# Row maxima by half batch and a shorter lag of the feed-forward stages in a 96-step software pipeline

## The chip, the cores and the metric

The kernel runs on one core of one Trainium2 chip. The metric is the device time of one execution in microseconds; smaller is better.

## The reference

The input `x` has 8 batches of 256 rows of 512 values, `ctx` 8 batches of 256 rows of 128 values. Cut to what matters:

```python
x = x + attention(layernorm(x), ctx, ctx)      # 32 query heads of 16, 8 key/value heads, softmax over 256 keys
h = quantize_activations(layernorm(x))         # blocks of 32 share a power-of-two scale
gate, up = h @ q(w_gate).T, h @ q(w_up).T      # 512 -> 2048, weights quantized in blocks of 32
x = x + quantize_activations(silu(gate) * up) @ q(w_down).T
```

All three weight matrices (2048x512) are quantized on the chip too.

## The kernel before

The program is one software pipeline written out by hand. Every engine runs the same loop `for s in range(FIRST, LAST)` and does, in step `s`, one piece of every stage whose lag fits: a stage with lag `LAG` works on unit `s - LAG`. The order inside a step is the order of the lines, engine by engine, and semaphores tie the engines together. A unit of attention is one key/value head of one batch (4 query heads): 64 units, 8 steps to a batch. A unit of the feed-forward part (FFN) is 512 of the 2048 inner columns of one tile of 128 rows: 4 steps to a tile, 64 units. Besides, 24 chunks of weights are normalized, rounded and transposed in the first 24 steps and the three after them.

The stages, with their lags before the change (`LAG_EXP` is 10):

- Layernorm of batch b: statistics, normalization, transposes of q and ctx in three groups ("q groups", each with three rounds between ScalarE and TensorE), a store to `q_scratch` in DRAM and reloads in head order: the first half of the query heads and the keys ("LOW", 12 transfers), later the other half ("HIGH", 6 transfers). SyncE issues all of these in one queue.
- Row maxima, lag 0: TensorE `max_scores` (L803), VectorE `row_max` (L630), four pairs a step.
- When all 8 units of a batch have their maxima: GpSimd splits the negated maxima into three bf16 terms (`LAG_NEG` 8), TensorE transposes them (`LAG_M` 9, "the M step"), ScalarE copies them to `mT` and issues three DMAs (L523) that lay them into rows 96 to 98 of `qT`.
- Scores with the maxima subtracted, lag 10: TensorE `exp_scores` (L821), ScalarE `exps` (L493). One step later `values` (L871), and ScalarE `attended`. After each half batch the outputs are transposed, divided and added to `x` (`LAG_OT`, two per step, lines L639, L643, L474).
- Second layernorm of a tile, lag 20 (`LAG_LN2`); in the step after it the normed tile is scaled (GpSimd `y8`, L416), clipped (VectorE `y8c`, L755), scaled back (GpSimd `yq`, L457); in the step after that TensorE transposes it (L915) and ScalarE copies it to `hT` (L578).
- FFN, lag 23: gate matmuls (L885), tanh (L543), VectorE `gth` (L736), up matmuls (L894), `u` (L750); a step later block maxima, `u8` on GpSimd (L411), `u8c` on VectorE (L741), `uq` on GpSimd (L452); another step later the transposes and the down matmuls (L927), and once in four steps the output row tile (L705).

The three PSUM banks `scores0..2` are passed round between `exp` and `max` units in program order: `exp0, max0, exp1, max1, ...`. So the third `max` unit of a step takes the bank of the second `exp` unit, and TensorE waits until ScalarE has read it. The FFN's scratch lies in the tile `ffn` over the buffers of the weight chunks; VectorE therefore waits for `w_placed` before the first second layernorm. At the start VectorE sets `va` to zero and three pieces of `kT` to one.

The lines that tie the M step to ScalarE's order, for the step `s`:

```python
exps(s, 0)
... tanh of the gate ...
extra(uses[0])     # M step: copy to mT, then 3 x act.dma_start
q_term(uses[0], 0)
exps(s, 1)
```

Of the kernel before, what the change touches and what calls it, by code (L numbers as in the profile page):

```python
# [37 lines left out]
G = H // KV  # L38
I = 2048
# [29 lines left out]
STEPS = B * KV  # L69
DELAYS = (5, 3)  # L70
# [7 lines left out]
def build(nc, x, ctx, w_gate, w_up, w_down, out):  # L78
    stack = ExitStack()
    with stack:  # L80
# [29 lines left out]
        nres = sb("nres", [P, NC, H], F32)  # L110
        ns = sb("ns", [P, NC, 3, H], BF16)
        mT = sb("mT", [3 * H, S], BF16)
# [7 lines left out]
        ffn = sb("ffn", [P, 5120], F32)  # L120
# [9 lines left out]
        y = part(0, E, F32)  # L130
        th = part(512, IB, F32)
        gth = part(1536, IB, F32)
        u = [part(first, IB, F32) for first in (2048, 4608)]
        y8, y8c, u8, u8c = (part(2560 + 128 * i, 128, F8) for i in range(4))
        yq, uq = (part(3072 + 256 * i, 256, BF16) for i in range(2))
        hT = part(3584, 512, BF16).rearrange("p (t c i) -> p t c i", t=2, c=EC)
# [147 lines left out]
        def extra_uses(s):  # L284

            for group in range(3):
                b = early(s, LAG_QT + group)
                if b is not None:
                    return [("q", 3 * b + group), None]
            b = batch(s, LAG_M)  # L290
            if b is not None:
                return [("m", b), None]
# [36 lines left out]
        def _(sp):  # L329
            sp.dma_start(xr[:, 0], x[0].rearrange("(c p) e -> p c e", p=P)).then_inc(x_loaded[0], 16)  # L330
            for s in range(FIRST, LAST):
                b = early(s, LAG_STATS)
                if b is not None:
                    if b >= 1:

                        sp.wait_ge(q_transposed, 3 * b)
                        sp.wait_ge(va_set, NC * b)
                    sp.dma_start(qc[:, :, E:QW], ctx[b].rearrange("(c p) e -> p c e", p=P)).then_inc(ctx_loaded, 16)
# [6 lines left out]
                b = early(s, LAG_STORE)  # L345
                if b is not None:
# [3 lines left out]
                b = 0 if s == LAG_STORE + DELAYS[0] else batch(s, LAG_LOW) or None  # L350
# [32 lines left out]
        def _(pool):  # L383
# [6 lines left out]
            for m, one, made in ((ident, 1.0, id_one), (identf, 1.0, idf_one), (minus, -1.0, minus_one)):  # L390
                gp.affine_select(out=m[:, :], in_=m[:, :], compare_op=ALU.not_equal, fill=one, base=0,
                                 pattern=[[-1, P]], channel_multiplier=1).then_inc(made, 1)
            pool.wait_ge(va_zero, 1)
# [12 lines left out]
            for s in range(FIRST, LAST):  # L406
                v = stage(s, LAG_FFN + 1)
# [4 lines left out]
                t = tile(s, LAG_LN2 + 1)  # L412
                if t is not None:
                    pool.wait_ge(y_inved, t + 1)
                    pool.wait_ge(y8c_done, t)
                    gp.tensor_tensor(blocks(y8), blocks(y), spread(y_inv[:, :]), ALU.mult, saturate=False).then_inc(y8_done, 1)  # L416
# [20 lines left out]
                b = batch(s, LAG_NEG)  # L437
                if b is not None:
                    pool.wait_ge(max_done, 4 * KV * (b + 1))
                    pool.wait_ge(m_transposed, b)  # L440
                    gp.tensor_copy(ns[:, :, 0, :], nm[:, b % 2]).then_inc(n_one, 1)
                    pool.wait_ge(n_one, b + 1)
                    gp.tensor_tensor(nres[:, :, :], nm[:, b % 2], ns[:, :, 0, :], ALU.subtract).then_inc(n_res, 1)
# [3 lines left out]
                    gp.tensor_tensor(ns[:, :, 2, :], nres[:, :, :], ns[:, :, 1, :], ALU.subtract).then_inc(n_three, 1)  # L447
                v = stage(s, LAG_FFN + 1)
# [4 lines left out]
                t = tile(s, LAG_LN2 + 1)  # L453
                if t is not None:
                    pool.wait_ge(y8c_done, t + 1)
                    pool.wait_ge(h_transposed, t)
                    gp.tensor_tensor(blocks(yq), blocks(y8c), spread(y_exp[:, :]), ALU.mult).then_inc(yq_done, 1)  # L457
# [19 lines left out]
        def _(act):  # L477
# [37 lines left out]
            def extra(use):  # L515

                if use and use[0] == "m":
                    act.wait_ge(m_transposed, use[1] + 1)
                    act.wait_ge(m_loaded, 48 * use[1])
                    sc.activation(mT[:, :], abank_bf[0:3 * H, 0:S], ACT.Copy).then_inc(abank_read, 1)  # L520
                    act.wait_ge(abank_read, a_read[use])
                    for t in range(3):
                        act.dma_start(qT[use[1] % 2][KROWS + t:KROWS + t + 1, :, :], mT[t * H:t * H + H, :]).then_inc(m_loaded, 16)  # L523

            for n in range(3):
                load_weights(n)
            for s in range(FIRST, LAST):
# [41 lines left out]
                if t is not None:  # L569
                    act.wait_ge(l2_shift, t + 1)  # L570
                    act.wait_ge(y8_done, t)
                    sc.activation(y, xr[:, t // NC, t % NC], ACT.Identity, bias=shift2[:, :], scale=rstd2[:, :]).then_inc(l2_done, 1)
                t = tile(s, LAG_HT)
# [5 lines left out]
                exps(s, 3)  # L579
                if in_q(uses):  # L580
                    attended(s)
# [17 lines left out]
        def _(dve):  # L599
            ve = nc.vector  # L600
            ve.memset(va[:, :, :, :, :], 0.0).then_inc(va_zero, 1)
            for i in range(3):
                ve.memset(kT[i][KROWS:MROWS, :, :], 1.0).then_inc(k_ones, 1)
# [15 lines left out]
            def row_max(s, n):  # L619
# [5 lines left out]
                if n == 0 and g % KV == 0 and b >= 2:  # L625
                    dve.wait_ge(n_res, b - 1)
# [66 lines left out]
            for s in range(FIRST, LAST):  # L693
# [22 lines left out]
                if t is not None:  # L716
                    xt = xr[:, t // NC, t % NC]
                    if t == 0:
                        dve.wait_ge(w_placed, NCHUNK)
# [13 lines left out]
                if vg is not None:  # L733
                    dve.wait_ge(th_done, vg + 1)
                    dve.wait_ge(u_done, vg)
                    ve.scalar_tensor_tensor(gth, th, 1.0, gate_ps[:, :], ALU.add, ALU.mult).then_inc(gth_done, 1)  # L736
                v = stage(s, LAG_FFN + 1)
# [13 lines left out]
                t1 = tile(s, LAG_LN2 + 1)  # L751
                if t1 is not None:
                    dve.wait_ge(y8_done, t1 + 1)
                    dve.wait_ge(yq_done, t1)
                    ve.tensor_scalar(y8c, y8, 7.5 / 64, -7.5 / 64, ALU.min, ALU.max, saturate=False).then_inc(y8c_done, 1)  # L755
# [27 lines left out]
        def _(pe):  # L783
# [23 lines left out]
            def exp_scores(s, n):  # L807
# [16 lines left out]
            def extra(use):  # L824
# [15 lines left out]
                if kind == "m":  # L840
                    pe.wait_ge(n_three, i + 1)
                    pe.wait_ge(abank_read, a_read[use] - 1)
                    for c in range(NC):
                        last = te.transpose(abank_bf[0:3 * H, c * P:c * P + P], ns[:, c].rearrange("p t h -> p (t h)"), ident[:, :])
# [30 lines left out]
            for s in range(FIRST, LAST):  # L875
# [34 lines left out]
                t = tile(s, LAG_HT)  # L910
                if t is not None:
# [18 lines left out]
                if in_q(uses):  # L930
                    values(s)
                extra(uses[1])
# [27 lines left out]
```

## Time and profile before

| | |
|---|---|
| Time, median of 3 runs | 610.93 us (609.81 to 611.48) |
| Profiled execution, its own time | 612.38 us |
| Span of the profiled execution | 610.6 us |
| VectorE busy | 523.3 us, 86% |
| TensorE busy | 469.8 us, 77% |
| ScalarE, GpSimd busy | 352.4 us, 322.1 us |
| Mean granted TensorE clock | 0.972 of full speed |

The span runs from the first to the last instruction of the program; the remaining 1.8 us of the profiled execution lie around it. The share of busy time is an average over stages with different limits: the beginning has no FFN, the end has no row maxima.

### The profile page before, as it was taken

The numbers are of one execution on the slowest core, as the hardware profiler recorded it, in microseconds if no ns is written. First come the engines' busy times: TensorE is split into PE (matmuls) and PEld (weight loads), VectorE is DVE, ScalarE is ACT, GpSimd is POOL, SyncE is SP. The second block draws the span as 40 slices with busy tenths as digits, with TensorE's granted clock in tenths as the row PEclk, the third lists the DMA queues.
The fourth block names the chain that finished last, engine by engine and source line by source line (L and its number), as shares of the span: only waits on it lengthen the run. The fifth ranks groups of instructions, "written<-read, shape, count | busy, mean of one in ns | idle before, by whom it ended". The sixth has DMA issues, their size and how long they took to land.

```text
span 610.6 us, 10415 instructions
## 1 busy us (share of the span) xinstructions
PE 469.8 (77%) x3293; PEld 238.8 (39%) x3344; DVE 523.3 (86%) x1020; ACT 352.4 (58%) x641; POOL 322.1 (53%) x364
## 2 busy tenths in 40 slices
PE   0414556467777789998999999899999989987785
PEld 0212333223333345454544545454444544442231
DVE  8995999999857589989989997999999887787763
ACT  1653444258757747765865686566565677643221
POOL 3784665565523055436545653654555466566643
PEclk9999999998889989999999999999999999998877
DMA  5397698821915925295263509226250000000000
GB/s 193 125 189 168 151 168 186 199 75 35 144 32 67 94 60 89 30 132 74 42 77 91 75 14 148 50 24 64 39 67 18 2 23 18 2 19 18 17 18 18
DMA packets 61878, 46.68 MB, mean 76 GB/s; under 512 B 3712, under 2 KB 52608, under 8 KB 61824
## 3 DMA queue, kind: packets, MB, share of 16 engines
q1 hardware_dynamic: 55168, 33.04, 35.2%
q10 hardware_dynamic: 6656, 12.98, 7.1%
q8 instruction: 27, 0.44, 0.4%
q14 instruction: 27, 0.22, 0.2%
HBM read 33.55 MB, written 12.06 MB: 75 GB/s over the span
## 4 chain that ended last, share of the span: by engine, by line
PE 39%; DVE 21%; issue 13%; POOL 9%; ACT 8%; DMA 4%; ACTq 2%; SPq 2%; POOLq 0%; DVEq 0%; another core or an unknown queue 0%
PE abank L871 7%; DVE nm L630 6%; PE wabs L927 6%; PE scores L803 5%; PE scores L821 5%; PE gate_ps L885 5%; PE up_ps L894 5%; DVE wmax L606 3%; DVE ffn L684 3%; POOL ffn L411 2%; ACTq L523 2%; ACT pt L493 2%; ACT qTs L504 2%; DVE ffn L676 2%; POOL ffn L452 2%
## 5 line engine op out<-in xcount | busy, mean ns | idle before, releaser
L630 DVE TENSOR_REDUCE nm<-scores 128x2 f32<-128x512 f32 x256 | 172.5, 681 | 32.7 <-PE scores L803 31.7
L493 ACT ACTIVATE pt<-scores 128x512 f32<-128x512 f32 x256 | 150.5, 595 | 40.2 <-PE scores L821 35.6
L411 POOL TENSOR_TENSOR ffn<-ffn,u_inv 128x512 fp8e4<-128x512 f32 x64 | 67.2, 1049 | 137.0 <-DVE u_inv L616 137.0
L803 PE MATMUL scores<-kT,qT 96*128 96x256 bf16 x512 | 109.7, 304 | 31.9 <-ACT pt L493 24.7
L821 PE MATMUL scores<-qT,kT 99*128 99x512 bf16 x256 | 101.7, 397 | 3.6 <-DVE nm L630 2.2
L803 PEld LDWEIGHTS scores<-kT,qT 96*128 96x128 bf16 x512 | 50.5, 107 | 79.3 <-ACT pt L493 40.0
L452 POOL TENSOR_TENSOR ffn<-ffn,u_exp 128x512 bf16<-128x512 fp8e4 x64 | 67.0, 1048 | 26.7 <-DVE ffn L741 24.3
L420 POOL TENSOR_TENSOR ffn<-ffn,wscale 128x1024 bf16<-128x1024 bf16 x24 | 45.7, 1902 | 58.0 <-DVE ffn L690 58.0
L927 PE MATMUL wabs<-wT,ffn 128*128 128x512 bf16 x239 | 65.9, 391 | 11.5 <-ACT ffn L552 8.0
L871 PE MATMUL abank<-pt,va 128*32 128x256 f32 x1024 | 71.5, 398 | 1.5 <-ACT qTs L504 1.0
L894 PE MATMUL up_ps<-wT,ffn 128*128 128x512 bf16 x243 | 65.2, 388 | 4.5 <-DVE ffn L750 3.8
L885 PE MATMUL gate_ps<-wT,ffn 128*128 128x512 bf16 x239 | 65.1, 392 | 1.7 <-DVE ffn L736 0.8
L543 ACT ACTIVATE ffn<-gate_ps 128x512 f32<-128x512 f32 x64 | 38.2, 597 | 48.9 <-PE gate_ps L885 48.8
L552 ACT ACTIVATE ffn<-wabs 128x512 bf16<-128x512 bf16 x64 | 38.2, 597 | 36.8 <-PE wabs L902 36.8
L534 ACT ACTIVATE wabs<-ffn 128x1024 f32<-128x1024 f32 x24 | 24.7, 1027 | 50.0 <-DVE ffn L684 32.9
L741 DVE TENSOR_SCALAR ffn<-ffn 128x512 fp8e4<-128x512 fp8e4 x64 | 39.6, 619 | 12.1 <-POOL ffn L411 12.1
L736 DVE SCALAR_TENSOR_TENSOR ffn<-ffn,gate_ps 128x512 f32<-128x512 f32 x64 | 43.4, 678 | 4.0 <-ACT ffn L543 3.9
L504 ACT ACTIVATE qTs<-abank 128x512 bf16<-128x512 f32 (+1 forms) x72 | 37.7, 524 | 14.1 <-PE abank L860 11.3
L513 ACT ACTIVATE oT<-abank 128x256 f32<-128x256 f32 x64 | 24.7, 386 | 32.7 <-PE abank L871 32.7
L606 DVE TENSOR_REDUCE u_max<-ffn 128x16 f32<-128x512 f32 x64 | 43.2, 675 | 0.3
L750 DVE TENSOR_TENSOR ffn<-ffn,up_ps 128x512 f32<-128x512 f32 x64 | 43.3, 676 | 0.1
L871 PEld LDWEIGHTS abank<-pt,va 128*32 128x32 f32 x1024 | 27.7, 112 | 30.2 <-issue 15.7
(80 smaller groups left out, 730.0 us busy)
## 6 DMA issues: line engine op xcount, KB each, us to landing
qT<-q_scratch SPq DMA_DIRECT2D x96, 128.0 KB, 5.6
q_scratch<-qTs SPq DMA_DIRECT2D x8, 960.0 KB, 9.0
xr<-in_x SPq DMA_DIRECT2D x8, 512.0 KB, 8.1
out<-xr SPq DMA_DIRECT2D x16, 256.0 KB, 2.1
xr<-in_L_ffn_w_gate ACTq DMA_DIRECT2D x6, 512.0 KB, 4.4
kT<-q_scratch SPq DMA_DIRECT2D x48, 64.0 KB, 6.3
xr<-in_L_ffn_w_up ACTq DMA_DIRECT2D x5, 512.0 KB, 6.7
xr<-in_L_ffn_w_down ACTq DMA_DIRECT2D x5, 512.0 KB, 5.6
```

What stands on the lines that cost most here:

```text
L411: gp.tensor_tensor(blocks(u8), blocks(u[v % 2]), spread(u_inv[:, :]), ALU.mult, saturate=False).then_inc(u8_done, 1)
L452: gp.tensor_tensor(blocks(uq), blocks(u8c), spread(u_exp[v % 2][:, :]), ALU.mult).then_inc(uq_done, 1)
L493: sc.activation(pt[g % 2][:, tc, hp * 512:hp * 512 + 512], s_bank["exp", 4 * g + n][:, :], ACT.Exp, scale=float(D) ** -0.5).then_inc(exp_d ...
L504: sc.activation(qTs[:, term, first:last, :].rearrange("p q s -> p (q s)"), abank[:, 0:(last - first) * S], ACT.Copy).then_inc((q_one, q_tw ...
L606: return ve.tensor_reduce(out_, in_.rearrange("p (n o) -> p n o", o=BLK), AX.X, ALU.max, apply_absolute_value=True)
L630: ve.tensor_reduce(nm[:, b % 2, c, h:h + 2], scores, AX.X, ALU.max, negate=True).then_inc(max_done, 1)
L803: last = te.matmul(s_bank["max", 4 * g + n][:, j * S:j * S + S], qT[b % 2][0:KROWS, G * kv + 2 * hp + j, c * P:c * P + P], kT[b % 3][0:KRO ...
L821: te.matmul(s_bank["exp", 4 * g + n][:, :], kT[b % 3][0:MROWS, kv, tc * P:tc * P + P], qT[b % 2][0:MROWS, h:h + 2, :].rearrange("p h s -> ...
L871: last = te.matmul(abank[32 * j:32 * j + 32, 0:S], va[:, g // KV % 4, tc, g % KV, :], pt[g % 2][:, tc, j * S:j * S + S], start=(tc == 0), ...
L885: last = te.matmul(gate_ps[:, :], hT[:, t % 2, c, :], wT[:, 0, c * I + col:c * I + col + IB], start=(c == 0), stop=(c == EC - 1))
L894: last = te.matmul(up_ps[:, :], hT[:, t % 2, c, :], wT[:, 1, c * I + col:c * I + col + IB], start=(c == 0), stop=(c == EC - 1))
L927: last = te.matmul(down_ps, uT[:, v % 2, j, :], wT[:, 2, c * E:c * E + E], start=(c == 0), stop=(c == IC - 1))
```

## The change

- The row maxima are split, transposed and laid into `qT` by half batch (`half_batch`, 4 units): twice as many M steps, each with half the heads. `LAG_NEG`, `LAG_M`, `LAG_EXP` become 4, 5, 6; everything that hangs on `LAG_EXP` moves with it. M steps then lie at steps 5, 9, 13, ... 65.
- The transposes of the normed tile (`LAG_HT`) move into the step in which it is scaled and clipped, to that step's end on TensorE, and the copy to `hT` on ScalarE behind the step's last exp. In that step `y8` goes ahead of `u8`, `y8c` ahead of `u8c`, `yq` ahead of `uq`. `LAG_FFN` becomes 18.
- The first batch starts one step nearer to step 0 (`DELAYS`), and the program has 96 steps (from -10 to 85) where it had 100 (from -9 to 90). Weight chunks go with steps -10 to 13.
- From the third batch on the three q groups lie two steps apart (`q_group`), and the store follows the last of them.
- `ctx` of batch b + 1 is loaded from ScalarE's queue behind the last q group of batch b; `ctx` of the first batch is loaded at the very start.
- The fills go from VectorE to GpSimd (`va`) and ScalarE (three of `kT`).
- The FFN's scratch for the second layernorm gets room of its own (`ffn` 6144 words); the wait for `w_placed` goes from VectorE to TensorE's first gate.

```diff
-LAG_STORE = -9
-LAG_NEG = 8
-LAG_M = 9
-LAG_EXP = 10
+LAG_NEG = 4
+LAG_M = 5
+LAG_EXP = 6
 LAG_PV = LAG_EXP + 1
-LAG_OT = (LAG_EXP + 6, LAG_EXP + 9)
+LAG_OT = (LAG_EXP + 5, LAG_EXP + 9)
 LAG_LN2 = LAG_EXP + 10
-LAG_HT = LAG_LN2 + 2
-LAG_FFN = LAG_LN2 + 3
+LAG_HT = LAG_LN2 + 1
+LAG_FFN = LAG_LN2 + 2
-DELAYS = (5, 3)
+DELAYS = (4, 3)
...
+        def half_batch(s, lag):
+            k = s - lag
+            return k // 4 if 0 <= k < STEPS and k % 4 == 0 else None
+        def q_group(s):
+            for b in range(B):
+                for group in range(3):
+                    if b < len(DELAYS) and s == LAG_QT + KV * b + DELAYS[b] + group:
+                        return 3 * b + group
+                    if b >= len(DELAYS) and s == LAG_QT + KV * b + 2 * group:
+                        return 3 * b + group
+            return None
...
-                    sc.activation(mT[:, :], abank_bf[0:3 * H, 0:S], ACT.Copy).then_inc(abank_read, 1)
+                    sc.activation(mT[:, :], abank_bf[0:3 * HH, 0:S], ACT.Copy).then_inc(abank_read, 1)
                     act.wait_ge(abank_read, a_read[use])
+                    b, h = use[1] // 2, use[1] % 2 * HH
                     for t in range(3):
-                        act.dma_start(qT[use[1] % 2][KROWS + t:KROWS + t + 1, :, :], mT[t * H:t * H + H, :]).then_inc(m_loaded, 16)
+                        act.dma_start(qT[b % 2][KROWS + t:KROWS + t + 1, h:h + HH, :], mT[t * HH:t * HH + HH, :]).then_inc(m_loaded, 16)
...
+                if term == 2 and last == QW // P and b + 1 < B:
+                    act.wait_ge(q_transposed, 3 * (b + 1))
+                    act.wait_ge(va_set, NC * (b + 1))
+                    act.dma_start(qc[:, :, E:QW], ctx[b + 1].rearrange("(c p) e -> p c e", p=P)).then_inc(ctx_loaded, 16)
...
-            ve.memset(va[:, :, :, :, :], 0.0).then_inc(va_zero, 1)
-            for i in range(3):
-                ve.memset(kT[i][KROWS:MROWS, :, :], 1.0).then_inc(k_ones, 1)
...
                 if vf is not None:
                     t, col = vf // NB, vf % NB * IB
+                    if vf == 0:
+                        pe.wait_ge(w_placed, NCHUNK)
...
-                if n == 0 and kv == 0:
+                if n == 0 and g == 0:
                     pe.wait_ge(k_ones, 3)
-                    pe.wait_ge(m_loaded, 48 * (b + 1))
+                if n == 0 and kv % 4 == 0:
+                    pe.wait_ge(m_loaded, 48 * (g // 4 + 1))
...
-                t = tile(s, LAG_HT)
-                if t is not None:
-                    pe.wait_ge(yq_done, t + 1)
-                    pe.wait_ge(fbank_read, f_read["h", t] - 1)
-                    for j in range(EC):
-                        last = te.transpose(fbank_bf[:, j * P:j * P + P], yq[:, j * P:j * P + P], ident[:, :])
-                    last.then_inc(h_transposed, 1)
                 exp_scores(s, 3)
                 max_scores(s, 3)
                 v = stage(s, LAG_DOWN)
...
                 if in_q(uses):
                     values(s)
+                t = tile(s, LAG_HT)
+                if t is not None:
+                    pe.wait_ge(yq_done, t + 1)
+                    pe.wait_ge(fbank_read, f_read["h", t] - 1)
+                    if t == 0:
+                        pe.wait_ge(w_rounded, NCHUNK)
+                    for j in range(EC):
+                        last = te.transpose(fbank_bf[:, j * P:j * P + P], yq[:, j * P:j * P + P], ident[:, :])
+                    last.then_inc(h_transposed, 1)
                 extra(uses[1])
```

## Rows read from the trace of the kernel before

**Rows 1.** Windows by stage: length, busy us (instructions) of each engine, clock, DMA share, GB/s

```profile
0.00:58.03 58.03, 14.44 (x81) 9.60 (x83) 46.18 (x72) 24.81 (x35) 35.10 (x36) 1.00 0.67 169
58.03:161.66 103.63, 63.85 (x368) 33.19 (x368) 101.51 (x173) 56.52 (x88) 60.51 (x42) 0.98 0.68 134
161.66:207.17 45.51, 35.14 (x276) 16.07 (x279) 30.21 (x55) 31.72 (x61) 12.26 (x19) 0.93 0.55 76
...
270.42:325.08 54.66, 50.35 (x389) 26.96 (x395) 50.70 (x106) 37.77 (x75) 28.75 (x38) 1.00 0.50 79
...
379.80:431.94 52.14, 48.20 (x373) 25.23 (x379) 49.30 (x103) 32.11 (x62) 27.30 (x34) 1.00 0.42 51
...
483.34:540.77 57.43, 53.30 (x395) 25.38 (x402) 43.80 (x95) 39.87 (x77) 35.02 (x44) 1.00 0.05 16
540.77:600.31 59.54, 46.63 (x233) 20.05 (x236) 45.20 (x98) 18.48 (x31) 35.76 (x39) 0.89 0.04 14
600.31:610.60 10.29, 4.01 (x17) 1.31 (x16) 2.15 (x5) 1.19 (x2) 2.60 (x3) 0.69 0.07 25
```

**Rows 2.** Timeline of the start: start, duration, engine, line

```profile
7.75 1.76 DVE L603 MEMSET kT<- 3x2048 bf16 x1 [0.38 <-issue]
9.54 1.22 DVE L606 TENSOR_REDUCE wmax<-xr 128x32 f32<-128x1024 f32 x1
```

**Rows 3.** Line L483, the first three weight loads, issued at 0.73 to 1.77

```profile
L483 ACTq DMA_DIRECT2D xr<-in_L_ffn_w_gate x2: 482/491/500, 0.7 to 1.3; - x2
...
DMA to landing us min/median/max: 5.3/7.7/8.8
```

**Rows 4.** Timeline ahead of step 0, idle time and releaser in brackets

```profile
43.52 0.39 SPq L338 DMA_DIRECT2D qc<-in_ctx  x1
...
52.68 0.31 ACT L595 ACTIVATE va<-qc 128x128 f32<-128x128 f32 x1 [6.98 <-DMA qc<-in_ctx]
...
54.14 1.23 DVE L676 SCALAR_TENSOR_TENSOR ffn<-wabs,ffn 128x1024 f32<-128x1024 f32 x1 [5.52 <-ACT wabs L534]
...
58.03 0.69 DVE L630 TENSOR_REDUCE nm<-scores 128x2 f32<-128x512 f32 x1 [1.41 <-PE scores L803]
```

**Rows 5.** Line L364, the keys' half of the first LOW: issue ns min/median/max, first and last start

```profile
L364 SPq DMA_DIRECT2D kT<-q_scratch x6: 447/448/1673, 36.8 to 43.0; - x6
...
DMA to landing us min/median/max: 3.5/6.5/9.5
```

**Rows 6.** Windows of single steps, 33, 36, 38 and 39, columns as in the first group

```profile
278.76:285.52 6.76, 5.12 (x42) 2.53 (x42) 6.69 (x14) 3.57 (x8) 4.29 (x6) 1.00 0.31 91
...
298.00:305.00 7.00, 6.35 (x49) 3.25 (x49) 6.60 (x17) 6.11 (x13) 4.12 (x6) 1.00 0.00 0
...
312.32:319.34 7.02, 6.46 (x51) 3.53 (x52) 5.11 (x11) 5.00 (x12) 2.14 (x3) 1.00 1.09 109
319.34:325.08 5.74, 5.72 (x45) 2.94 (x45) 5.01 (x10) 3.72 (x8) 2.10 (x2) 1.00 1.11 242
```

**Rows 7.** Timeline of the M step 33

```profile
279.44 1.81 ACTq L523 DMA_DIRECT2D qT<-mT  x3
...
281.30 0.60 ACT L493 ACTIVATE pt<-scores 128x512 f32<-128x512 f32 x1 [1.89 <-PE scores L821]
...
281.95 0.39 PE L803 MATMUL scores<-kT,qT 96*128 96x256 bf16 x2 [1.59 <-ACT pt L493]
```

**Rows 8.** Timeline of the M step 17

```profile
177.38 0.56 PE L803 MATMUL scores<-kT,qT 96*128 96x256 bf16 x2 [1.90 <-ACT pt L493]
```

**Rows 9.** Window right behind that wait, columns as in the first group

```profile
177.50:180.90 3.40, 3.40 (x22) 1.03 (x20) 0.78 (x2) 1.34 (x3) 0.00 (x0) 0.50 0.00 0
```

**Rows 10.** Timeline of step 23 to 24

```profile
214.37 0.39 PE L803 MATMUL scores<-kT,qT 96*128 96x256 bf16 x2 [2.87 <-DMA kT<-q_scratch]
```

**Rows 11.** Groups by line: count, busy us, mean ns of one, idle before

```profile
L643 DVE TENSOR_TENSOR att<-abank,rden 128x256 f32<-128x256 f32 x32 | 13.6, 424 | 1.1
...
L578 ACT ACTIVATE ffn<-wabs 128x512 bf16<-128x512 bf16 x16 | 9.5, 596 | 1.3 <-PE wabs L915 1.3
...
L639 DVE RECIPROCAL rden<-abank 128x16 f32<-128x16 f32 x32 | 8.1, 252 | 7.3 <-PE abank L850 7.3
```

More of the change, by code:

```diff
@@ L38 @@
 G = H // KV
+HH = H // 2
 I = 2048
@@ L128, in part @@
             return v if dt == F32 else v.bitcast(dt)
-        y = part(0, E, F32)
+        y = part(4608, E, F32)
         th = part(512, IB, F32)
         gth = part(1536, IB, F32)
[L133 to L136, printed above, removed]
+        u = [part(first, IB, F32) for first in (2048, 0)]
+        u8, u8c, y8, y8c = (part(first, 128, F8) for first in (2816, 2944, 5120, 5248))
+        uq, yq = (part(first, 256, BF16) for first in (3328, 5376))
+        hT = part(5632, 512, BF16).rearrange("p (t c i) -> p t c i", t=2, c=EC)
         uT = part(4096, 512, BF16).rearrange("p (t c i) -> p t c i", t=2, c=IB // P)
@@ L284, in extra_uses @@
         def extra_uses(s):
[L286 to L292, printed above, removed]
+            i = q_group(s)
+            if i is not None:
+                return [("q", i), None]
+            i = half_batch(s, LAG_M)
+            if i is not None:
+                return [("m", i), None]
             for half in range(2):
@@ L330, in _ @@
             sp.dma_start(xr[:, 0], x[0].rearrange("(c p) e -> p c e", p=P)).then_inc(x_loaded[0], 16)
+            sp.dma_start(qc[:, :, E:QW], ctx[0].rearrange("(c p) e -> p c e", p=P)).then_inc(ctx_loaded, 16)
             for s in range(FIRST, LAST):
[L332 to L338, printed above, removed]
                 b = early(s, LAG_STATS + 1)
@@ L344, in _ @@
                     sp.dma_start(xr[:, b + 1], x[b + 1].rearrange("(c p) e -> p c e", p=P)).then_inc(x_loaded[b + 1], 16)
-                b = early(s, LAG_STORE)
-                if b is not None:
+                i = q_group(s - 1)
+                if i is not None and i % 3 == 2:
+                    b = i // 3
                     sp.wait_ge(abank_read, a_read["q", 3 * b + 2])
@@ L349, in _ @@
                                  qTs[:, :, :, :].rearrange("r t c s -> r (t c) s")).then_inc(q_stored, 16)
-                b = 0 if s == LAG_STORE + DELAYS[0] else batch(s, LAG_LOW) or None
+                b = 0 if q_group(s - 1) == 2 else batch(s, LAG_LOW) or None
                 if b is not None:
@@ L406, in _ @@
             for s in range(FIRST, LAST):
+                t = tile(s, LAG_LN2 + 1)
+                if t is not None:
+                    pool.wait_ge(y_inved, t + 1)
+                    pool.wait_ge(y8c_done, t)
+                    gp.tensor_tensor(blocks(y8), blocks(y), spread(y_inv[:, :]), ALU.mult, saturate=False).then_inc(y8_done, 1)
                 v = stage(s, LAG_FFN + 1)
@@ L447, in _ @@
                     gp.tensor_tensor(ns[:, :, 2, :], nres[:, :, :], ns[:, :, 1, :], ALU.subtract).then_inc(n_three, 1)
+                t = tile(s, LAG_LN2 + 1)
+                if t is not None:
+                    pool.wait_ge(y8c_done, t + 1)
+                    pool.wait_ge(h_transposed, t)
+                    gp.tensor_tensor(blocks(yq), blocks(y8c), spread(y_exp[:, :]), ALU.mult).then_inc(yq_done, 1)
                 v = stage(s, LAG_FFN + 1)
@@ L572, in _ @@
                     sc.activation(y, xr[:, t // NC, t % NC], ACT.Identity, bias=shift2[:, :], scale=rstd2[:, :]).then_inc(l2_done, 1)
+                exps(s, 3)
+                if in_q(uses):
+                    attended(s)
                 t = tile(s, LAG_HT)
@@ L624, in row_max @@
                 b, hp, c = g // KV, n // 2, n % 2
-                if n == 0 and g % KV == 0 and b >= 2:
-                    dve.wait_ge(n_res, b - 1)
+                if n == 0 and g % 4 == 0 and b >= 2:
+                    dve.wait_ge(n_res, 2 * (b - 2) + g % KV // 4 + 1)
                 dve.wait_ge(smax_ready, 4 * g + n + 1)
@@ L736, in _ @@
                     ve.scalar_tensor_tensor(gth, th, 1.0, gate_ps[:, :], ALU.add, ALU.mult).then_inc(gth_done, 1)
+                t1 = tile(s, LAG_LN2 + 1)
+                if t1 is not None:
+                    dve.wait_ge(y8_done, t1 + 1)
+                    dve.wait_ge(yq_done, t1)
+                    ve.tensor_scalar(y8c, y8, 7.5 / 64, -7.5 / 64, ALU.min, ALU.max, saturate=False).then_inc(y8c_done, 1)
                 v = stage(s, LAG_FFN + 1)
@@ L750, in _ @@
                     ve.tensor_tensor(u[vg % 2], gth, up_ps[:, :], ALU.mult).then_inc(u_done, 1)
[L751 to L755, printed above, removed]
                 row_max(s, 3)
@@ L931, in _ @@
                     values(s)
+                t = tile(s, LAG_HT)
+                if t is not None:
+                    pe.wait_ge(yq_done, t + 1)
[5 more added lines that the diff above has]
+                    last.then_inc(h_transposed, 1)
                 extra(uses[1])
```

40 lines of the change are left out of this document (16 added, 24 removed).

## The prediction

> **What bounds the kernel now.** I read the windows by stage first, then single steps, then the timeline where a step was longer than its neighbours. I cut the windows at the first row maximum of a step. Steps -9 to -1 end at 58.0 us, steps 0 to 14 (row maxima beside weight chunks) at 161.7, steps 15 to 22 (maxima and exps, no FFN yet) at 207.2, then come 41 steps with maxima and FFN up to 483.3, ten with exps and FFN, thirteen with FFN alone, and a drain of 10.3 [rows 1]. The reader should see three things there.
>
> First, VectorE is full from 58 to 162 (101.5 of 103.6 us) but has only 30.2 us of work in the 45.5 of steps 15 to 22, and 45.2 in the 59.5 of the FFN-only steps [rows 1]. What the lag of 23 costs are these thin stages at both ends.
>
> Second, in the full stage two engines are the limit at once: a cycle of 8 steps (one batch) takes 54.7 us, with VectorE busy for 50.7 and TensorE for 50.4; in cycles without layernorm work it is 52.1, 49.3 and 48.2 [rows 1]. Which one decides changes from step to step: step 33 is VectorE's (6.69 of 6.76, TensorE 5.12), step 39 is TensorE's (5.72 of 5.74), and step 38 with the third q group and the transposes for `hT` has both waiting (5.11 and 6.46 of 7.02) [rows 6].
>
> Third, the start is held by a late transfer. The second batch's ctx is issued at 43.5 behind the twelve transfers of LOW, holds ScalarE for 6.98 us, through it VectorE for 5.52, and step 0 follows 1.41 late at 58.03 [rows 4].
>
> **The change part by part.** All sums are in the span, 610.6 us.
>
> *Start to step 0.* VectorE's fills end where its first weight maximum starts, at 9.54 [rows 2]; the first weights have landed at 0.73 + 5.3 = 6.0 [rows 3]. With the fills on GpSimd and ScalarE, which have nothing to do before those weights are normalized, the chain starts 3.5 us sooner. ctx goes ahead of LOW, which takes 5.5 and 1.4 away. One more weight chunk lies ahead of step 0: the nine took 58.0 - 9.5 - 5.5 - 1.4 = 41.6, 4.6 each. New step 0: 58.0 - 3.5 - 5.5 - 1.4 + 4.6 = 52.2. Late next would be LOW: its last key transfer started at 43.0 and landed 9.5 later, at 52.5 [rows 5]; 3.5 sooner is 49.0, so it has 3 us left for the extra weight load that now runs beside it. I take 52.2; with LOW as the limit it could be 54.
>
> *Steps 0 to 13.* One step less: 103.6 x 14/15 = 96.7. Into it comes one half batch of attention outputs, two times 0.42 + 0.25 on a full VectorE = 1.3 [rows 11]. exps now begin at step 6 and two M steps (9, 13) fall beside weight copies on ScalarE; ScalarE had 56.5 of 103.6 [rows 1], so I add only 1.5. Sum 99.5.
>
> *Steps 14 to 17* take the place of 15 to 22. At the old mean of 45.5 / 8 = 5.7 they are 22.8; the one M step among the eight, where TensorE waited 1.9 us [rows 8], is now one among four: +2. Sum 24.8, which is 20.7 less. The work of the four lost steps is not lost, it is done in steps that also have FFN.
>
> *Full steps, 18 to 63.* These are 46, not 41. Per cycle of 8:
> - A second M step. Its three DMA issues hold ScalarE for 1.81 us, the second exp of the step starts late, and TensorE's third pair of max matmuls waits 1.59 [rows 7]. In step 33 this cost nothing, since VectorE had the output tile (L705) and `y8c` there and stayed busy [rows 6]. After the change the output tile moves to the steps of the second layernorm, so both M steps meet a light VectorE. With the transposes, +1.9 for the added one.
> - `hT` at the step's end. The copy takes 0.60 [rows 11] and the next gate needs it at once, after only one exp and one max unit (0.39 us for the two max matmuls [rows 7]): I estimate a bubble of 0.5, twice, +1.0. The order of GpSimd's and VectorE's pieces in that step (`y8` before `u8`, and so on) delays `uq` by one tile operation, but the transposes of `uq` come a step later: nothing in full steps.
> - The q groups two steps apart: two of three fall on steps where VectorE has the second layernorm and the output tile. Of the 1.9 that VectorE idles in step 38 [rows 6] I give back 1.5. The store and HIGH move together, a step later than before; ctx, 0.4 of issue on ScalarE, and LOW, sooner than before: no step waits for them, if HIGH lands before the fifth step of its batch. The 2.87 that LOW cost at step 24 [rows 10] is gone, since its wait on the exps comes four steps sooner.
>
> So 54.7 + 1.9 + 1.0 - 1.5 = 56.1 per cycle with q groups; without them I let VectorE's idle 2.8 cover half of the 2.9: 52.1 + 1.5 = 53.6. Steps 18 to 49 are four cycles, 224.4; the other 14 are 93.8; the first FFN step with nothing ahead of it +1: 319.2. The old stage, 207.2 to 483.3, took 276.1. Bounds: everything hidden gives 53.0 and 51.5 (212 + 90 + 1 = 303); nothing hidden and no gain from the q groups 57.6 and 55.0 (230.4 + 96.3 + 1 = 327.7).
>
> The count of M transfers is the term to doubt. The rows say that an issue costs the same for 64 KB (448 ns) as for 512 KB (491 ns) [rows 3, 5], so I charge a half M in full. The Trainium skill says so too (DMA: Bandwidth & Descriptors, Rules for kernel authors): small transfers should be merged into one, below 64 KB one pays mostly overhead; that speaks against this change, and the trace agrees by the two durations just named. If the cost went by bytes instead, two half Ms would cost what one did, the 1.9 would vanish, and the sum would be 46/8 x 1.9 = 11 lower.
>
> *From step 64 to the end.* Six steps with exps at 57.4 / 10 = 5.74 and twelve with FFN alone at 59.5 / 13 = 4.58, and the drain of 10.3 [rows 1]: 34.4 + 55.0 + 10.3 = 99.7. The chain from scaled tile to `hT` to gate has no step of slack here; I add 0.7 for each of four tiles, 2.8. Sum 102.5, where it was 127.3.
>
> *Sum.* 52.2 + 99.5 + 24.8 + 319.2 + 102.5 = 598.2, against 610.6: -12.4. The profiled execution itself took 612.4, which lies 1.5 over the median of the runs; I take the difference from the median: 610.9 - 12.4 = 598.5.
>
> **The rivals.**
> - *The M wait and the bubble are hidden.* The cycle keeps its 54.7 and 52.1: 218.8 + 91.2 + 1 = 311, which gives 590. For it: step 33 hid one. Against it: step 39 shows no slack on TensorE. With the regained idle of step 38 on top, 303 for the stage and 582.
> - *Nothing is hidden.* 327.7 for the stage, 607. For it: TensorE's chain decides the light steps.
> - *Slower than before, by the clock.* A wait of 1.90 in the M step 17 was followed by 3.4 us at half clock [rows 8, 9]; the wait of 1.59 in step 33 was not [rows 7, 6]. There are eleven M steps from 21 to 61. If the bubble of `hT` lengthens the wait past what the clock bears, each costs half of 3.4: 18.7 in all, and 617. It decides from eight such steps on (12.4 / 1.7 = 7.3). Against it: both full cycles shown ran at full clock throughout [rows 1].
>
> **How the numbers follow.** Forecast 0.50, around 598.5 (593 to 604); hidden 0.22 (590), hidden with the idle regained 0.06 (582); nothing hidden 0.14 (604 to 611); half clock 0.08 (617). About 0.3%, 1.8 us, can be told from no change, so below 609.1 is faster: 0.86; within 609.1 to 612.8: 0.05, from the upper end of "nothing hidden"; slower 0.09. The range 585 to 611 leaves out the half clock and most of the 0.06.
>
> **What would show it.** Right: the first row maximum near 52; no wait of ScalarE on ctx before it; four steps between the last weights and the first gate, in some 25 us; cycles of 55 to 57 with VectorE's idle in M steps and in the step after; no wait on LOW. Wrong: cycles at 53 (a second M costs nothing); a granted clock of 0.5 within the full steps; LOW or HIGH landing late because the store now goes out beside them; first row maximum at 55 or later.

## The result, and the profile after

The changed kernel takes 648.75 us (641.7 to 652.44, four runs), the one before 610.37 beside it: ratio 1.058 [1.053, 1.064]. By that ratio it is slower by 36 us where 12 us of gain were forecast. The ratio leaves out the slowest of the four, which is the profiled execution (652.44 us, span 650.3), so causes are read below from single steps and from other kernels.

Windows of after, cut as in [rows 1] (steps -10 to -1, 0 to 13, 14 to 17, 18 to 63, 64 to the end, then the cycles 32 to 39 and 56 to 63; columns: length, busy us of TensorE, weight load, VectorE, ScalarE, GpSimd, clock, DMA share, GB/s):

```profile
0.00:55.32 55.32, 16.01 (x90) 10.24 (x91) 43.33 (x74) 32.62 (x40) 40.30 (x39) 1.00 0.73 186
55.32:164.65 109.33, 68.17 (x417) 34.15 (x416) 96.63 (x166) 60.28 (x96) 60.01 (x51) 0.88 0.66 125
164.65:192.02 27.37, 21.27 (x153) 9.84 (x152) 16.74 (x32) 18.29 (x34) 9.26 (x13) 0.85 0.45 76
192.02:540.07 348.05, 298.96 (x2238) 152.41 (x2237) 281.74 (x597) 207.59 (x407) 164.52 (x229) 0.99 0.39 54
540.07:650.30 110.23, 83.08 (x469) 35.52 (x466) 67.62 (x150) 41.94 (x77) 57.40 (x67) 0.86 0.04 15
297.35:361.87 64.52, 53.69 (x397) 27.39 (x396) 49.73 (x108) 37.98 (x76) 29.70 (x42) 0.97 0.46 66
483.65:540.07 56.42, 50.23 (x383) 25.33 (x382) 49.10 (x104) 33.01 (x64) 28.68 (x39) 1.00 0.16 26
```

The forecast for the five stages was 52.2, 99.5, 24.8, 319.2 and 102.5. The full stage is 28.9 over it, and its two cycles say where to look: 56.4 us where no layernorm runs, 64.5 where one does (52.1 and 54.7 before [rows 1]). VectorE has no more work in the second than before (49.73 us busy, 50.70 [rows 1]), in 10 us more time. The waits of VectorE and TensorE (us in total, times, longest):

```profile
DVE nm L648 <- PE scores L819: 78.1, 69, 5.6
DVE ffn L752 <- ACT ffn L564: 15.9, 6, 3.5
```

```profile
PE scores L838 <- DMA qT<-mT: 24.9, 10, 4.9
PE wabs L951 <- POOL ffn L463: 7.4, 3, 2.9
```

TensorE now waits ten times for the transfers that lay the split maxima into `qT`. The chain that ended last has the line `DMA qT<-mT` with 10% of the span, the largest of all lines. The time from issue to landing of the 48 M transfers, all 8 KB:

```profile
DMA to landing us min/median/max: 1.8/5.9/8.6
```

Before it was 2.1/2.2/3.0, with twice the bytes in each. Step 33 shows why (timeline: start, duration, queue or engine, line; in brackets idle time and releaser; L357 is the store, L383 HIGH, L539 the M step, L352 the load of `x`):

```profile
301.50 0.38 SPq L357 DMA_DIRECT2D q_scratch<-qTs  x1
301.98 5.01 SPq L383 DMA_DIRECT2D qT<-q_scratch  x6
306.42 1.81 ACTq L539 DMA_DIRECT2D qT<-mT  x3
307.03 0.67 SPq L352 DMA_DIRECT2D xr<-in_x  x1
...
316.13 0.61 PE L838 MATMUL scores<-qT,kT 99*128 99x512 bf16 x1 [4.18 <-DMA qT<-mT]
...
317.21 0.69 DVE L648 TENSOR_REDUCE nm<-scores 128x2 f32<-128x512 f32 x1 [5.62 <-PE scores L819]
```

and the DMA share (second last column) of the stretch of HIGH's issue and of the one from the M issue to the wait's end:

```profile
301.98:306.42 4.44, 3.97 (x33) 1.64 (x31) 4.15 (x9) 2.91 (x6) 3.68 (x8) 1.00 0.95 260
306.42:316.13 9.71, 4.17 (x38) 1.90 (x36) 4.17 (x9) 3.06 (x6) 3.21 (x3) 1.00 1.07 135
```

The six transfers of HIGH are issued from 4.4 us ahead of the M transfers, and the DMA engines show a mean busy share of 0.95 and 1.07 until these have landed. Each of the three M transfers lands 0.2 to 0.4 us behind the transfer of SyncE that was issued just ahead of it; for the third that is the load of `x`. That load is not needed for the delay: steps 41 and 49 have none near, and their M transfers land after 6.2 to 6.9 us.

In before the order was the other way round: the M step of [rows 7] issued at 279.44, and SyncE's queue sent HIGH 4.3 us behind it. It was held first by the output store at 280.06, then for 2.8 us by HIGH's own wait for the exp scores of step 33 (L379 is the output store, L374 is HIGH, L370 its wait for the exp scores; the second block shows waits of SyncE's queue between 278 and 290, us in total, times, longest):

```profile
280.06 0.35 SPq L379 DMA_DIRECT2D out<-xr  x1
280.51 0.38 SPq L338 DMA_DIRECT2D qc<-in_ctx  x1
283.74 2.77 SPq L374 DMA_DIRECT2D qT<-q_scratch  x6
```

```profile
SPq L379 <- DVE xr L705: 17.7, 1, 17.7
SPq L370 <- PE scores L821: 2.8, 1, 2.8
```

Both holds are gone in after: with `LAG_EXP` 6 the exp scores that HIGH waits for come four steps sooner, and the output store comes a step sooner, in step 32 (298.66). What HIGH follows now is the store of the q groups, 0.5 us ahead of it.

The other M step of the cycle, 37, has LOW in the place of HIGH. With the output tile moved by a step, the output store stands ahead of LOW in SyncE's queue and holds it back until just before the M step (L388 is the output store, L372 and L373 are LOW):

```profile
332.22 0.36 SPq L388 DMA_DIRECT2D out<-xr  x1
332.75 0.31 SPq L372 DMA_DIRECT2D qT<-q_scratch  x1
...
337.97 0.45 SPq L373 DMA_DIRECT2D kT<-q_scratch  x1
339.97 1.79 ACTq L539 DMA_DIRECT2D qT<-mT  x3
...
347.15 0.39 PE L838 MATMUL scores<-qT,kT 99*128 99x512 bf16 x1 [1.67 <-DMA qT<-mT]
```

Step lengths (first row maximum to first row maximum) follow the landings: steps 33 and 37 take 12.12 and 9.16 us, where M steps 57 and 61, whose transfers land in 1.8 to 1.9 us, take 7.33 and 7.32. TensorE's clock falls to 0.5 for 3.4 us behind the 4.18 us wait (316.1 to 319.5), as in [rows 8, 9]. Past step 64 there is no such transfer; there the new `hT` chain stands in the open:

```profile
596.74 0.61 PE L951 MATMUL wabs<-ident,ffn 128*128 128x128 bf16 x4 [2.87 <-POOL ffn L463]
597.39 0.60 ACT L602 ACTIVATE ffn<-wabs 128x512 bf16<-128x512 bf16 x1 [4.61 <-PE wabs L951]
...
598.04 1.89 PE L904 MATMUL gate_ps<-wT,ffn 128*128 128x512 bf16 x4 [0.69 <-ACT ffn L602]
...
600.60 0.69 DVE L752 SCALAR_TENSOR_TENSOR ffn<-ffn,gate_ps 128x512 f32<-128x512 f32 x1 [2.66 <-ACT ffn L564]
```

TensorE waits 2.87 us for the normed tile, and the gate's four matmuls then take 1.89 us, at half clock.

### The profile page after: what moved, and what is told of

It is laid out like the page before. It is cut to its first block, busy times and chain, and to the rows that moved or that the text cites. A ratio compares the mean times of both kernels' runs of the same rounds, so it can differ in the third digit from the quotient of the medians.

```text
span 650.3 us, 10600 instructions
## 1 busy us (share of the span) xinstructions
PE 487.5 (75%) x3360; PEld 242.1 (37%) x3360; DVE 506.1 (78%) x1016; ACT 360.7 (55%) x652; POOL 331.5 (51%) x397
## 4 chain that ended last, share of the span: by engine, by line
PE 34%; issue 17%; POOL 15%; DVE 14%; DMA 11%; ACT 6%; ACTq 3%; POOLq 0%; DVEq 0%
DMA qT<-mT 10%; PE gate_ps L904 6%; PE abank L888 6%; PE wabs L939 5%; PE scores L838 4%; PE up_ps L913 4%; PE scores L819 4%; POOL ffn L437 4%; POOL ffn L430 4%; DVE nm L648 4%; ACTq L539 3%; ACT pt L504 2%; DVE u_max L624 2%; PE abank L867 2%; DVE xr L723 1%
## 5 line engine op out<-in xcount | busy, mean ns | idle before, releaser
L819 PE MATMUL scores<-kT,qT 96*128 96x256 bf16 x512 | 108.3, 299 | 37.9 <-ACT pt L504 35.3
L838 PE MATMUL scores<-qT,kT 99*128 99x512 bf16 x256 | 103.6, 405 | 27.3 <-DMA qT<-mT 24.9
L819 PEld LDWEIGHTS scores<-kT,qT 96*128 96x128 bf16 x512 | 48.9, 105 | 87.8 <-ACT pt L504 54.3
L888 PE MATMUL abank<-pt,va 128*32 128x256 f32 x1024 | 74.5, 412 | 3.0 <-DVE att L661 2.2
L939 PE MATMUL wabs<-wT,ffn 128*128 128x512 bf16 x256 | 68.4, 390 | 10.3 <-ACT ffn L573 10.2
L904 PE MATMUL gate_ps<-wT,ffn 128*128 128x512 bf16 x256 | 72.2, 407 | 3.3 <-ACT ffn L602 3.3
L913 PE MATMUL up_ps<-wT,ffn 128*128 128x512 bf16 x256 | 68.8, 392 | 0.3 <-DVE ffn L771 0.3
L838 PEld LDWEIGHTS scores<-qT,kT 99*128 99x128 bf16 x256 | 25.4, 99 | 64.9 <-DMA qT<-mT 26.6
```

The lines of the kernel that those rows point to most:

```text
L819: last = te.matmul(s_bank["max", 4 * g + n][:, j * S:j * S + S], qT[b % 2][0:KROWS, G * kv + 2 * hp + j, c * P:c * P + P], kT[b % 3][0:KRO ...
L838: te.matmul(s_bank["exp", 4 * g + n][:, :], kT[b % 3][0:MROWS, kv, tc * P:tc * P + P], qT[b % 2][0:MROWS, h:h + 2, :].rearrange("p h s -> ...
L888: last = te.matmul(abank[32 * j:32 * j + 32, 0:S], va[:, g // KV % 4, tc, g % KV, :], pt[g % 2][:, tc, j * S:j * S + S], start=(tc == 0), ...
L904: last = te.matmul(gate_ps[:, :], hT[:, t % 2, c, :], wT[:, 0, c * I + col:c * I + col + IB], start=(c == 0), stop=(c == EC - 1))
L913: last = te.matmul(up_ps[:, :], hT[:, t % 2, c, :], wT[:, 1, c * I + col:c * I + col + IB], start=(c == 0), stop=(c == EC - 1))
L939: last = te.matmul(down_ps, uT[:, v % 2, j, :], wT[:, 2, c * E:c * E + E], start=(c == 0), stop=(c == IC - 1))
```

## The experiments

Theory A: the M transfers land late because HIGH and LOW, from SyncE's queue, are under way beside them. Theory B: the half-batch M, now twice per batch, is itself too dear (issues, copies, more small transfers). Theory C: the `hT` chain has no slack and costs most of it. Ratios are against the kernel before on the same chip.

**e1: SyncE paced.** LOW's second half, HIGH and the store wait until the M transfers ahead of them have landed, and HIGH goes ahead of the store.

```diff
+    sp.wait_ge(m_loaded, 48 * 2 * b)            # ahead of HIGH
+    if b >= 1 and t == 3:                       # within LOW
+        sp.wait_ge(m_loaded, 48 * (2 * b - 1))
-    i = q_group(s - 1)                          # store
+    early_store, late_store = q_group(s - 1), q_group(s - 3)
+    i = early_store if early_store in (2, 5) else late_store if late_store is not None and late_store > 5 else None
+    if b >= 2: sp.wait_ge(m_loaded, 48 * (2 * b - 2))
```

> The changed kernel, but SyncE's large transfers keep out of the way of the M transfers: the store, HIGH and the second half of LOW wait until the M step of their stretch has landed, and HIGH goes ahead of the store. Theory A (the M transfers land 6 to 8.5 us after issue, where they took 2.2 in the kernel before, because they queue beside the store, HIGH and LOW; TensorE's first exp of the next step waits for them): M transfers land in about 2 us from step 9 on, TensorE's wait on them goes from 24.9 us to under 5, steps 25, 33 and 41 fall from 10 to 12 us to about 7.5, and the time falls by 25 to 35 us, to some 615 to 620. Rival B (three more DMA issues on ScalarE per half batch hold up the exps): no change beyond 5 us. Rival C (the transposes for hT at the step's end): no change beyond 5 us, the last 20 steps as long as before the edit.

621.51 us, ratio 1.020 [1.015, 1.024]. All M transfers land in 1.8 to 2.5 us, steps 33 and 37 take 7.34 and 7.32, and no wait of TensorE for them is left. The steps that differ by over 0.3 us from after are the M steps and the ones behind them; summed over the steps the difference is 28.1 us in the two profiles, and 24 of the 36 by the ratios. A holds.

```profile
DMA to landing us min/median/max: 1.8/1.9/2.5
...
284.58:342.08 57.50, 52.04 (x397) 26.73 (x396) 49.70 (x108) 37.76 (x76) 29.66 (x42) 1.00 0.44 74
```

The cycle 32 to 39 is 57.5 now, 64.5 in after, 54.7 in before.

**e2: one M row.** The maxima go as one bf16 term with one transfer; two of three terms are left out of the computation.

```diff
-MROWS = KROWS + 3
+MROWS = KROWS + 1
-                    for t in range(3):
+                    for t in range(1):
```

> The changed kernel with one row of the negated maxima (the bf16 top term) laid into qT instead of three: one DMA issue per M step where there were three. The softmax does not depend on what is subtracted from a row, so the result changes only by rounding. Theory A: the one transfer still lands 5 to 7 us after issue where SyncE's transfers are in flight, so the waits shrink by about the 1.2 us that two issues took: 10 to 15 us less, the steps 25, 33 and 41 still over 9 us. Rival B (issue time on ScalarE): the M steps without other traffic (57, 61) fall from 7.3 to about 6.2, and the whole by 16 x 1.2 = 19 us or more. Rival C: 5 us or less.

636.25 us, ratio 1.044 [1.039, 1.048]. With a third of the transfers the contended ones still land after 5 to 8.9 us (steps 33 and 37: 9.62 and 9.18). So B is not what makes them late, and the whole is 9 us shorter than after by the ratios. But the uncontended M steps fall from 7.33 to 6.05: the three issues are worth 1.28 us each time.

**e3: `hT` in the step after, as before the change** (FFN lag 19, the old order of the `y` and `u` pieces; the rest of the change stays).

```diff
-LAG_HT = LAG_LN2 + 1
-LAG_FFN = LAG_LN2 + 2
+LAG_HT = LAG_LN2 + 2
+LAG_FFN = LAG_LN2 + 3
```

> The changed kernel with the transposes for hT back in the step after the scaling, ahead of that step's last exp and max units, the old order of the y and u pieces, and the FFN one step later (lag 19). Theory C (the chain from scaled tile to hT to gate inside one step and over its edge has no slack where only FFN runs): the last 20 steps lose the long pairs (74 with 75 and 78 with 79 are 13.4 us, 7.0 in the kernel before), 15 to 22 us less there, one step more costs 4: in all 10 to 18 us less, and nothing changes in steps 9, 25, 33. Theory A: steps 25, 33 and 41 stay over 9 us. If hT at the step's end costs only what the prediction charged (0.7 a tile), the time does not fall.

615.55 us, ratio 1.007 [1.004, 1.010]: 31 us better than after by the ratios, more than C alone was to give. The time from step 64 on falls by 10.5 (99.7 for 110.2), but M steps 33 and 37 fall too, to 7.94 and 7.36. With FFN a step later the output store is back at its old place in SyncE's queue and holds HIGH until the first M transfer is out; the three land after 3.0 to 4.7 us:

```profile
297.38 0.35 SPq L388 DMA_DIRECT2D out<-xr  x1
297.41 1.81 ACTq L539 DMA_DIRECT2D qT<-mT  x3
297.83 3.14 SPq L383 DMA_DIRECT2D qT<-q_scratch  x6
```

The experiment moved more than `hT`, which the expectation had not seen: the output tile and its store too. e6 repeats it with the M transfers on time.

**e4: more slack for M.** `LAG_EXP` from 6 to 10, so four steps lie between an M step and the first exp that needs it.

```diff
-LAG_EXP = 6
+LAG_EXP = 10
```

> The changed kernel with the exps four steps later (LAG_EXP 10, all behind it four steps later), M steps where they are: an M transfer has five steps to land instead of one. Theory A: TensorE no longer waits for M transfers at all, the cycles of the full stage fall from 62 us to about 57, while the four thin steps and the late LOW of the kernel before come back (20 to 25 us): the sum falls by 5 to 20 us. Rival B: the cycles stay near 62 since the issues are the same, and the time rises by 15 to 25 us.

630.78 us, ratio 1.036 [1.030, 1.043]. The cycle is 57.5, as when paced; the four thin steps at both ends are back, which costs what was to be saved there. But it is not the slack that does it: from step 13 on the M transfers themselves land in 1.8 to 2.5 us. With the exps four steps later HIGH's wait for the exp scores holds it again, as in before, and it goes out 4.3 us behind the M transfers, issued at 281.05:

```profile
276.14 0.38 SPq L357 DMA_DIRECT2D q_scratch<-qTs  x1
285.35 2.77 SPq L383 DMA_DIRECT2D qT<-q_scratch  x6
```

So the longer lag is enough to put HIGH behind the M transfers, with the output store and the q groups where they are in after. Whether slack by itself would hide late landings, no run here shows.

**e5: LOW two steps sooner in SyncE's order.**

```diff
-LAG_LOW = -3
+LAG_LOW = -5
```

> The changed kernel with one number other: SyncE takes LOW two steps earlier in its order (LAG_LOW -5 for -3), ahead of the output store of the step before the M step. Theory A2 (SyncE works through its queue in order; since the output row tile moved from the steps 1 modulo 4 to the steps 0 modulo 4, LOW waits behind an output store until just ahead of the M step 5 of each batch, and its twelve transfers are what that step's M transfers queue beside): the M transfers of steps 29, 37 and 45 land in about 2 us where they took 6, those steps fall from 9.2 to about 7.4, while steps 25, 33 and 41, beside the store and HIGH, stay over 9; 8 to 14 us less in all. If LOW's place in the queue does not matter, the time stays within 4 us of the changed kernel.

652.96 us, ratio 1.065 [1.059, 1.072]: a miss. Step 37 does fall to 7.31 and its M transfers land in 1.8 us, but LOW, whose own wait on the exp scores of step 33 now ends last, goes out at 313.54, just behind that step's M transfers (309.16) and HIGH (304.72):

```profile
319.67 0.61 PE L838 MATMUL scores<-qT,kT 99*128 99x512 bf16 x1 [4.96 <-DMA qT<-mT]
```

Step 33 grows to 12.91 and the next from 7.61 to 8.33; the cycle is 64.6 as in after. The backlog was moved, not removed.

**e6: paced, and `hT` as before the change** (e1 and e3 together).

> SyncE's transfers kept apart from the M transfers and the transposes for hT in the step after, lag 19: the first and third of the earlier edits together. If theories A and C are separate costs, the gains add where they do not overlap: full cycles of about 55.5 us (57.5 with the first alone, 56.6 with the third alone), the end as with the third alone (99.7 us), in all 596 to 602 us, which is faster than the kernel before by 1.5 to 2.5%. If both cure the same wait, the time is no better than the better of the two, some 615 us.

605.70 us, ratio 0.991 [0.987, 0.995]: faster than the kernel before by 1%, less than the 1.5 to 2.5% expected. Against e1 it shows what the edit of e3 is worth with the M transfers on time, `hT` and the output tile together: the cycle 32 to 39 goes from 57.50 to 55.83, and the whole falls by 16 us.

```profile
281.05:336.88 55.83, 51.01 (x390) 26.84 (x396) 51.20 (x108) 38.08 (x76) 29.47 (x42) 1.00 0.46 76
```

**e7: e6 with one M row** (two of three terms left out, as in e2).

> The same with one row of the negated maxima in place of three, so one DMA issue on ScalarE per M step. Rival B as a third separate cost: each M step loses the 1.28 us that it lost in steps 57 and 61 of the one-row kernel, some 12 to 18 us in all: 580 to 588 us. If ScalarE's issues are hidden once the landings are on time, no change against the two edits together.

588.07 us, ratio 0.962 [0.958, 0.966], at the upper end of what was expected; the cycle is 54.0.

**e8: e6 with one M transfer of all three rows.** Nothing is left out here.

```diff
-for t in range(3):
-    act.dma_start(qT[b % 2][KROWS + t:KROWS + t + 1, h:h + HH, :], mT[t * HH:t * HH + HH, :]).then_inc(m_loaded, 16)
+act.dma_start(qT[b % 2][KROWS:MROWS, h:h + HH, :], mT[:, :]).then_inc(m_loaded, 16)
```

> The paced version with hT in its old step, computing everything, with the three terms of a half batch laid into qT by one DMA in place of three. Theory (the M step costs by issues on ScalarE): as with one row, steps 33 and 37 at 6.8 in place of 7.1 and 7.35, 586 to 592 us in all. Rival (it costs by the bytes, three rows of 8 KB): as the paced version with three issues, 603 to 607; or, if one transfer spread over three target rows lands later than 3 us, more than that.

588.51 us, ratio 0.964 [0.960, 0.968], the same as with one row: the cost goes by issues, not by bytes. The issue takes 0.75 us for 24 KB, in place of 1.81 for three of 8 KB, and TensorE's wait in step 33 is 0.31 (1.59 in [rows 7]). The trace has no landing of it, but TensorE waits for it only once, for 0.3 us:

```profile
282.55 0.75 ACTq L545 DMA_DIRECT2D qT<-mT  x1
...
284.00 0.39 PE L826 MATMUL scores<-kT,qT 96*128 96x256 bf16 x2 [0.31 <-ACT pt L511]
...
285.50 2.78 SPq L390 DMA_DIRECT2D qT<-q_scratch  x6
```

Its cycle is 54.13 with layernorm work and 52.05 without, what before has with half as many M steps.

```profile
274.08:328.21 54.13, 51.75 (x397) 26.66 (x396) 50.79 (x107) 38.17 (x76) 29.43 (x42) 1.00 0.48 78
```

**e9: the kernel before with one M transfer**, the same edit in its place.

> The kernel before, with its one M per batch laid into qT by one DMA in place of three; all else as it was. Theory, by what step 33 of before showed (the wait of TensorE hid beside a VectorE that was busy): 607 to 610.5, no more than 0.6% faster. Rival: the M issues were on the path in before as well, 1.28 us for each of eight M steps: 600 to 602.

607.86 us, ratio 0.996 [0.993, 0.999]. In the old placement the issues were hidden but for 2 us. So most of e8's gain is not this edit alone: e8 is 19 us faster than e9.

**e10: HIGH alone held** until the M transfers of its step have landed; the store and LOW stay.

```diff
+    sp.wait_ge(m_loaded, 48 * 2 * b)            # ahead of HIGH
```

> The changed kernel with HIGH alone held until the M transfers of its step have landed; the store and LOW stay where they are. Theory (M steps 9, 17, 25 ... wait behind the backlog of store and HIGH, M steps 13, 21, 29 ... behind that of LOW): landings of 2 to 4 us at steps 25, 33, 41, 49, unchanged at 29, 37, 45, 53; step 33 at 7.5 to 8.5 in place of 12.1; 628 to 637 us. Rival (the backlog only moves, as with LOW two steps sooner): step 37 grows by what 33 loses, 643 to 654.

627.70 us, ratio 1.029 [1.024, 1.034].

```profile
DMA to landing us min/median/max: 1.8/1.9/6.4
```

The M transfers of steps 25, 33, 41 and 49 land in 1.8 to 1.9 us. The store is still issued ahead of them, but in step 33 it has landed when they go out. Those of 29, 37, 45 and 53, beside LOW, land in 5.5 to 6.4. Step 33 takes 7.35, step 37 8.67. By the ratios, HIGH, with the load of `x` that waits behind it in the queue, is worth 18 us of the 36, and what e1 holds besides (the second half of LOW and the store) another 6.

## Why the prediction was wrong

**The step that failed** is the sentence on the q groups, "The store and HIGH move together, a step later than before; ... no step waits for them". HIGH did not move later: from 4.3 us behind the M step's issue it came to 4.4 ahead of it. And I asked who waits for HIGH and LOW, and not what their traffic does to others. The M transfer was priced by its issue on ScalarE (1.81 us) and by TensorE's third pair of matmuls; its landing, 2.1 to 3.0 us in before and 5.2 to 8.5 beside LOW and HIGH in the full steps 25 to 53 of after, was in no term of the sum. [Rows 7] show the issue in a calm stretch. HIGH is freed by the lag of the exps (e4): I counted the wait on the exps that comes four steps sooner as a gain for LOW, and did not ask what the same wait had held back at HIGH. The output store went from behind LOW to ahead of it by the new FFN lag. Both were to be had from the program order and the queue's timeline of before; neither was followed. Cost: some 24 us (after to e1), among them the half clock behind the waits, which I had only as a rival and by another cause.

The Trainium skill (DMA: Bandwidth & Descriptors, Issuing engines are not separate DMA queues) says that transfers issued by different engines share the same 16 DMA engines and interleave; e10 agrees, with 1.8 us against 8.5 for the same 8 KB. Its section Queues, rings and completion order adds that the engines take turns between queues packet by packet, by which a small transfer would pass a backlog quickly, and that a transfer's semaphore increment lands only behind every earlier write of that DMA engine, across queues, by which it would not. The 8.5 us fit the second, as does the landing of each M transfer in step 33 just behind the transfer ahead of it; no run here separates the two.

**`hT` at the step's end** is mis-sized too, and not where e1 minus e6 first points. In full steps I had 0.5 a tile, so 1.0 a cycle; e1 minus e6 gives 1.67. But e6 also moves the output tile, and most of the 1.67 is that: steps 32 and 36, where in e1 the output tile stands beside the second layernorm and VectorE is nearly full, take 7.72 in e1 and 7.14 and 7.13 in e6, which makes 1.2. Step 32 in e1, then in e6 (columns as above; VectorE is busy for 7.44 and 6.86):

```profile
284.58:292.30 7.72, 6.75 (x50) 3.35 (x49) 7.44 (x18) 5.36 (x12) 4.96 (x10) 1.00 0.15 51
281.05:288.19 7.14, 6.58 (x49) 3.29 (x49) 6.86 (x17) 5.48 (x12) 4.98 (x10) 1.00 0.06 18
```

I had looked at the output tile's new place only for the M steps and the q groups. What is left for `hT` in full steps is at most about 0.5 a cycle, less than I had. From step 64 on I had 0.7 a tile and 102.5 in all; the same code takes 110.8 in e1 and 105.9 in e10, at a granted clock of 0.86 and 0.90, and e6, with a step more, 102.7. In e1 and in e10 TensorE waits there for `yq` with nothing else to do, 7.4 us in three waits, and half clock stretches the gate behind it (1.89 us above); how much of the stage runs at half clock differs from execution to execution. In total e6 gains some 16 us, where I had 8.6 for `hT` and nothing for the output tile.

**The second M step** was right in kind, ScalarE's three issues hold up the step, and of the right order in size: in the changed kernel itself a calm M step pays 1.28 for them (e2), and I had 1.9. In e6 the cycle is 55.83 and 53.80 with three issues, in e8 54.13 and 52.05 with one, 1.7 for two M steps. The row from which I took it hid its cost, and e9 shows that all but 2 us was hidden all over before. My reason why it would no longer be, that the output tile moves away, does not explain this: in e6 the output tile is back in the M steps (VectorE is busy for 6.77 of the 7.11 us of step 33), and the issues still cost 16 us. Why they were hidden in before and are not there stays open. That it goes by transfers and not by bytes, which I charged "in full", is shown by e8. The q groups gave less than the 1.5 I took for them: a cycle with layernorm work is 2.0 longer than one without in e6, and was 2.5 longer before [rows 1], so about 0.5. All in all e1 has 57.50 and 55.8 to 56.4 where 56.1 and 53.6 stood. That is the price of "nothing is hidden" for the cycles (57.6 and 55.0), which I gave 0.14.

**The start**: 55.3, not 52.2. The weight maximum starts at 5.82, as forecast from the load (6.0), and ScalarE no longer waits on ctx. But in the last step ahead of step 0 VectorE waits 2.42 us for a load of `w_up` that was issued at 38.00, among the last of LOW's twelve transfers and just ahead of the load of `x`, and took 11.7 us to land:

```profile
49.72 1.22 DVE L624 TENSOR_REDUCE wmax<-xr 128x32 f32<-128x1024 f32 x1 [2.42 <-DMA xr<-in_L_ffn_w_up]
```

I had named LOW as the limit and looked at LOW's own landing, not at the weight load beside it: the same blind spot as in the failed step.

**Steps 0 to 13** took 106.0 in e1, 99.5 were forecast. VectorE is busy for 96.7 of them, so its work is not what the sum missed; it waits 9.2 us on max matmuls, where before had 2.5. One M transfer in place of three takes 2.5 away (105.9 in e6, 103.4 in e8). e4, whose exps begin at step 10 in place of 6, takes 98.6, near the forecast:

```profile
55.43:154.03 98.60, 60.78 (x329) 31.64 (x328) 95.16 (x162) 50.61 (x76) 58.52 (x49) 0.97 0.63 129
```

So what the sum missed, at 1.5 us, is the exps and what hangs on them beside the weight chunks; which part of it, stays open.

**What was right**: steps 14 to 17 in 24.3 (e1, forecast 24.8), and the use of the shorter lags: with the three costs taken away the kernel takes 588.5, near the 590 of the rival in which the M wait and the bubble are hidden. That the numbers are so close is partly luck: the start and steps 0 to 13 of e8 are 6.6 us over that rival's terms, and its steps 18 to 63 are 7 under. The lower bound of my cycles, 53.0 and 51.5, had no row behind it: 54.7 less the 1.5 of the q groups is 53.2, and nothing I named takes 52.1 to 51.5.

## What to carry to other kernels

When a step moves, write down for every queue what stands ahead of it and behind it before and after, and what each wait that now ends sooner had held back. Price a small transfer on the critical path by what is in flight when it is issued, not by its issue or its landing in a calm row. A wait at the head of an in-order queue also paces what is behind it; when it ends sooner it can set free a burst at the wrong place, and a wait on the small transfer's semaphore then helps (e1, e10) where sending a part of the burst sooner did not (e5). And before a stage is issued twice as often, merge its transfers: here that alone was worth 2 us in the old order and 16 us in e6.

## What the runs showed of the hardware

- An 8 KB transfer from ScalarE's queue landed in 1.8 to 1.9 us where a 960 KB store of SyncE's queue had just landed (e10, step 33), and mostly in 5 to 8.9 us behind six or twelve transfers of 64 and 128 KB from that queue (after, e2).
- One issue of 24 KB, 48 rows into three, held ScalarE for 0.75 us (e8), one of 8 KB for 0.61 (after): three rows in one issue cost 0.14 us more than one.
- A low clock cost little where VectorE was the limit: steps 0 to 14 of e9 ran at a mean clock of 0.59 and took 105.1 us, VectorE busy for 101.7; in before they took 103.6 at 0.98 [rows 1].

```profile
58.19:163.27 105.08, 65.37 (x370) 33.04 (x368) 101.66 (x174) 57.03 (x89) 60.45 (x42) 0.59 0.67 133
```
